# A graph layer: VectorE's first chunks among the splits of B, and the bias b0 added to A behind the edge loop

**Profiler page.** One profiled execution on the slowest core, in us unless ns is written; L12 is line 12 of the kernel. 1 busy time (PEld: TensorE's weight loads), 2 busy tenths in 40 slices (PEclk: granted clock), 3 DMA queues, 4 the chain that ended last, 5 costly groups with the idle time before them and its releaser, 6 DMA issues.

```text
span 1120.6 us, 19927 instructions
## 1 busy us (share of the span) xinstructions
PE 803.1 (72%) x5034; PEld 454.4 (41%) x5038; DVE 905.5 (81%) x2678; ACT 856.9 (76%) x1274; POOL 818.4 (73%) x835
## 2 busy tenths in 40 slices
PE   6505887787687785886867858868778688841597
PEld 6502444444343342443434425434334244420365
DVE  7599888888697896996978869969789699875474
ACT  4653988988599697896987969969879789810375
POOL 5577777777777777777777777777777777774772
PEclk9955998998899898998998989989989799975699
DMA  8619876877688676886886768768768687774353
GB/s 215 175 54 297 241 218 198 236 227 213 173 247 243 198 227 186 253 235 176 250 237 197 226 190 252 231 177 249 221 197 241 189 244 228 219 226 153 94 151 101
DMA packets 80055, 232.02 MB, mean 207 GB/s; under 512 B 19222, under 2 KB 39190, under 8 KB 66775
## 3 DMA queue, kind: packets, MB, share of 16 engines
q1 hardware_dynamic: 53047, 174.44, 49.1%
q0 software_dynamic: 26768, 56.54, 21.5%
q10 hardware_dynamic: 144, 0.13, 0.1%
HBM read 115.40 MB, written 115.65 MB: 206 GB/s over the span
## 4 chain that ended last, share of the span: by engine, by line
POOL 61%; issue 23%; DVE 7%; DMA 4%; PE 4%; ACT 0%; DVEq 0%; POOLq 0%; ACTq 0%; SPq 0%
POOL ring L500 57%; POOL ring L529 4%; DMA ring<-B_rows,src_t 2%; PE pM L722 2%; DVE ring L1116 2%; DVE edges L1029 1%; DVE oh_lo L1065 1%; DVE ring L1128 1%; DVE AB L1019 1%; PE pT L713 1%; DVE AB L1035 1%; DMA X<-x_dram 0%; ACT AB L553 0%; PE pO L873 0%; DVE oh_hi L1072 0%
## 5 line engine op out<-in xcount | busy, mean ns | idle before, releaser
L500 POOL DMA_INDIRECT ring<-B_rows,src_t x760 | 754.1, 992 | 243.0 <-issue 228.0
L790 PE MATMUL pM<-edges,AB 128*128 128x384 bf16 x2352 | 606.0, 341 | 0.0
L790 PE MATMUL pM<-edges,tiles 128*128 128x384 bf16 x1176 | 403.5, 343 | 208.9 <-DVE edges L1055 160.0
L608 ACT ACTIVATE edges<-w_both,tiles 128x384 bf16<-128x384 f32 x840 | 441.3, 601 | 109.3 <-PE pM L790 106.7
L1116 DVE SCALAR_TENSOR_TENSOR ring<-ring,drop 128x128 f32<-128x128 f32 x760 | 259.5, 341 | 97.7 <-DMA ring<-B_rows,src_t 66.6
L611 ACT ACTIVATE edges<-edges,ones 128x1920 bf16<-128x1920 bf16 x168 | 318.4, 1895 | 5.5
L790 PEld LDWEIGHTS pM<-edges,AB 128*128 128x128 bf16 x2352 | 238.8, 102 | 148.9 <-issue 28.0
L1128 DVE SCALAR_TENSOR_TENSOR ring<-ring,keep 128x128 f32<-128x128 f32 x832 | 285.2, 343 | 0.0
L790 PEld LDWEIGHTS pM<-edges,tiles 128*128 128x128 bf16 x1176 | 118.7, 101 | 357.2 <-DVE edges L1055 202.0
L1055 DVE TENSOR_SCALAR edges<-pT,tiles 128x384 bf16<-128x384 f32 x336 | 204.2, 608 | 36.3 <-issue 36.3
L1065 DVE TENSOR_TENSOR oh_lo<-pO,lo_b 128x512 bf16<-128x512 f32 x208 | 141.7, 681 | 19.1 <-PE pH L753 17.8
(11 more groups left out here) (144 smaller groups left out, 386.0 us busy)
## 6 DMA issues: line engine op xcount, KB each, us to landing
run_rows<-ring SPq DMA_DIRECT2D x103, 1024.0 KB, 5.1
ring<-edge_attr_dram SPq DMA_DIRECT2D x104, 448.0 KB
ring<-B_rows,src_t POOLq DMA_INDIRECT x760, 2.7
ring<-edge_attr_dram SPq DMA_DIRECT2D x104, 60.0 KB
X<-x_dram SPq DMA_DIRECT2D x6, 448.0 KB, 6.8
B_rows<-AB SPq DMA_DIRECT2D x6, 448.0 KB, 3.0
out_dram<-ring SPq DMA_DIRECT2D x7, 256.0 KB, 2.9
ring<-edge_attr_dram SPq DMA_DIRECT2D x73, 4.0 KB
```

Source lines behind the costliest of these rows:

```text
L500: pool.indirect_dma_start(gat[:, s, j, :], None, B_rows, bass.IndirectOffsetOnAxis(ap=src_t[:, k0 + j:k0 + j + 1], axis=0)).then_inc(signa ...
L608: ins = act.activation(oh_act[r][:, k, :], names_sb, ACT.Abs, bias=node_neg[:, t:t + 1])
L790: mm = pe.matmul(pGT[q], B_parts[part][:, t, :], hot, start=(t == 0 and part == 0), stop=(t == NT - 1 and part == 2))
```

**Timings so far.**

| what | before |
|---|---|
| median of 3 runs | 1120.83 us (1120.65 to 1122.8) |
| the profiled execution, its own time | 1122.29 us |
| span of the profile | 1120.6 us |
| busy: TensorE / VectorE / ScalarE / GpSimd | 803.1 / 905.5 / 856.9 / 818.4 us |
| gathers of L500: count, busy, mean of one | 760, 754.1 us, 992 ns |
| share of GpSimd's L500 in the chain that ended last | 57% |

**Reference program.**

```python
h = maximum(layernorm(x), 0)
msg = concat([h[dst], h[src] - h[dst]]) @ W.T + b0          # L0: per edge
x = x + relu(segment_max(msg, dst))                         # per node
h = maximum(layernorm(x), 0)
agg = segment_sum(edge_attr_128, dst)                       # L1: per node
model_in = concat([h, agg, u[0]])
x = x + (relu(relu(model_in @ W1 + b1) @ W2 + b2) @ W3 + b3)
```

**Change tried.** TensorE multiplies for the carry flags and for c1 ahead of A's products, and no longer spreads b0 there. ScalarE scales A behind its splits of B. VectorE's chunks of the first turn stand between the splits: chunk 0 behind the first subtraction, chunk 1 behind four groups, chunk 2 behind the rest, then the split of `b3`, then chunk 3. TensorE spreads b0 behind the loop, and VectorE adds it to A there. ScalarE waits for the split of `b3` before its first one-hots, and the split drops its third, unused subtraction.

```diff
@@ -280,6 +280,8 @@
         carry_turned = sem("carry_turned")
         run_ready = sem("run_ready")
         run_turned = sem("run_turned")
+        b0_spread = sem("b0_spread")
+        b3_ready = sem("b3_ready")
         fix_in = sem("fix_in")
         fix_ready = sem("fix_ready")
         fix_out = sem("fix_out")
@@ -570,11 +572,6 @@
             take_B(NG - 1)
 
 
-            for g in peeled(act, NG):
-                for h in range(2):
-                    take_scaled(g, h, a_ready, a_taken, slice(D, 2 * D), pM[:, 2 + h])
-
-
             def split1(g):
 
                 ts = slice(g * GROUP, (g + 1) * GROUP)
@@ -591,6 +588,10 @@
                 if g + 1 < NG:
                     split1(g + 1)
                 split2(g)
+
+            for g in peeled(act, NG):
+                for h in range(2):
+                    take_scaled(g, h, a_ready, a_taken, slice(D, 2 * D), pM[:, 2 + h])
 
             def take_picked(i, q):
 
@@ -613,6 +614,7 @@
 
             act.wait_ge(node_ready, 2)
             act.wait_ge(parts_ready, NG)
+            act.wait_ge(b3_ready, 1)
             for i, q in pe_loops(act):
                 act.wait_ge(names_ready, i - FIRST + 1)
                 act.activation(names_sb, names[q], ACT.Copy).then_inc(names_taken, 1)
@@ -733,18 +735,15 @@
                     product(g, h, pM[:, h], w0T[:, 0:D], b_ready, b_taken)
             pe.wait_ge(pe_src_picked, 1)
             pe.transpose(pO[0:PE_TILES, P:2 * P], pe_src, ident[:]).then_inc(pe_src_turned, 1)
+            pe.wait_ge(diag_ready, 1)
+            pe.matmul(pT[:, 1, 0:P], ones[:], diag[:], start=True, stop=True).then_inc(thr_ready, 1)
+            pe.wait_ge(w_in, 16 * 10)
+            pe.wait_ge(pe_src_set, 1)
+            pe.matmul(pO[:, 256:257], w1[:, 2, :], u_col[:], start=True, stop=True).then_inc(u_ready, 1)
             for g in range(NG):
                 for h in range(2):
                     product(g, h, pM[:, 2 + h], w0T[:, D:2 * D], a_ready, a_taken)
 
-            pe.wait_ge(w_in, 16 * 10)
-            pe.wait_ge(pe_src_set, 1)
-            pe.matmul(pO[:, 256:257], w1[:, 2, :], u_col[:], start=True, stop=True).then_inc(u_ready, 1)
-
-
-            pe.wait_ge(diag_ready, 1)
-            pe.matmul(pT[:, 1, 0:P], ones[:], diag[:], start=True, stop=True)
-            pe.matmul(pT[:, 1, P:2 * P], ones[0:1, :], b0_rows[0:1, :], start=True, stop=True).then_inc(thr_ready, 1)
 
 
             def histogram(i, s):
@@ -816,6 +815,7 @@
             pe.wait_ge(run_ready, 2)
             pe.transpose(pM[:, 0, 0:P], runT[:, 0, 0:P], ident[:])
             pe.transpose(pM[:, 0, P:2 * P], runT[:, 1, 0:P], ident[:]).then_inc(run_turned, 1)
+            pe.matmul(pT[:, 1, 0:P], ones[0:1, :], b0_rows[0:1, :], start=True, stop=True).then_inc(b0_spread, 1)
 
             pe.wait_ge(count_ready, 1)
             pe.matmul(pO[:, 0:NT], prefix_u[:], count[:], start=True, stop=True)
@@ -993,33 +993,10 @@
             dve.wait_ge(pe_src_turned, 1)
             dve.tensor_copy(pe_srcT, pO[0:PE_TILES, P:2 * P]).then_inc(pe_src_set, 1)
 
-            dve.wait_ge(u_ready, 1)
-            dve.tensor_tensor(c1_col[:], pO[:, 256:257], b1_col[:], ALU.add).then_inc(c1_ready, 1)
-
-            dve.wait_ge(w_in, 16 * 10)
-            dve.memset(b3_rows[:], 0.0).then_inc(dve_own, 1)
-            dve.memset(ones_b[:], 1.0).then_inc(dve_own, 1)
-            own += 2
-            for m in range(3):
-                dve.tensor_copy(b3_part[:], b3_f[:]).then_inc(dve_own, 1)
-                dve.wait_ge(dve_own, own + 1)
-                row = slice(32 * m, 32 * m + 1)
-                dve.tensor_copy(b3_rows[row, :], b3_part[row, :]).then_inc(dve_own, 1)
-                dve.tensor_tensor(b3_f[:], b3_f[:], b3_part[:], ALU.subtract).then_inc(dve_own, 1)
-                dve.wait_ge(dve_own, own + 3)
-                own += 3
-
             dve.wait_ge(thr_ready, 1)
             dve.tensor_copy(thr_row[:, 1, :], pT[:, 1, 0:P]).then_inc(dve_own, 1)
             dve.tensor_scalar(thr_row[:, 0, :], pT[:, 1, 0:P], 1.0, BIG, ALU.subtract, ALU.mult).then_inc(dve_own, 1)
             own += 2
-
-            dve.wait_ge(a_taken[0], NG)
-            dve.wait_ge(a_taken[1], NG)
-            dve.tensor_tensor(A, A, pT[:, 1, P:2 * P].rearrange("p (a d) -> p a d", a=1).to_broadcast([P, NT, D]),
-                              ALU.add).then_inc(dve_own, 1)
-            own += 1
-
 
             def split_rest(g):
                 ts = slice(g * GROUP, (g + 1) * GROUP)
@@ -1034,13 +1011,6 @@
                 dve.wait_ge(part2_ready, g + 1)
                 dve.tensor_tensor(B_parts[2][:, ts, :], rest[g % 2], B_parts[1][:, ts, :], ALU.subtract
                                   ).then_inc(parts_ready, 1)
-
-            dve.wait_ge(dve_own, own)
-            split_rest(0)
-            for g in range(NG):
-                if g + 1 < NG:
-                    split_rest(g + 1)
-                split3(g)
 
             def one_hot(i, q, m):
 
@@ -1134,7 +1104,43 @@
                         ins.then_inc(sum_done[s], 1)
                     beside(i, s, q, j)
 
-            for i in range(4):
+            dve.wait_ge(dve_own, own)
+            dve.wait_ge(u_ready, 1)
+            dve.tensor_tensor(c1_col[:], pO[:, 256:257], b1_col[:], ALU.add).then_inc(c1_ready, 1)
+
+            def b3_parts(own):
+
+                dve.wait_ge(w_in, 16 * 10)
+                dve.memset(b3_rows[:], 0.0).then_inc(dve_own, 1)
+                dve.memset(ones_b[:], 1.0).then_inc(dve_own, 1)
+                own += 2
+                for m in range(3):
+                    dve.tensor_copy(b3_part[:], b3_f[:]).then_inc(dve_own, 1)
+                    dve.wait_ge(dve_own, own + 1)
+                    row = slice(32 * m, 32 * m + 1)
+                    dve.tensor_copy(b3_rows[row, :], b3_part[row, :]).then_inc(dve_own, 1)
+                    own += 2
+                    if m < 2:
+                        dve.tensor_tensor(b3_f[:], b3_f[:], b3_part[:], ALU.subtract).then_inc(dve_own, 1)
+                        own += 1
+                    dve.wait_ge(dve_own, own)
+                dve.nop(nofuse=True).then_inc(b3_ready, 1)
+                return own
+
+            split_rest(0)
+            chunk(0, 0, 0)
+            for g in range(4):
+                split_rest(g + 1)
+                split3(g)
+            chunk(0, 1, 0)
+            for g in range(4, NG):
+                if g + 1 < NG:
+                    split_rest(g + 1)
+                split3(g)
+            chunk(0, 2, 0)
+            own = b3_parts(own)
+            chunk(0, 3, 0)
+            for i in range(1, 4):
                 for s in range(SLOTS):
                     chunk(i, s, i % 2)
             with dve.Fori(2, LOOPS // 2 - 1) as g:
@@ -1186,6 +1192,12 @@
 
 
 
+            dve.wait_ge(b0_spread, 1)
+            dve.tensor_tensor(A, A, pT[:, 1, 0:P].rearrange("p (a d) -> p a d", a=1).to_broadcast([P, NT, D]),
+                              ALU.add).then_inc(dve_own, 1)
+            own += 1
+            dve.wait_ge(dve_own, own)
+
             def own_before(g, h):
                 return own + (g * 2 + h) * 3
```

**Predicted.** The prediction took GpSimd's gathers to bound the kernel from the first gather to the edge loop's end. Removing one wait, 2.53 us less the usual 0.30, gave 1120.8 - 2.2 = 1118.5 us, rounded, between 1115.5 and 1121.3 us.

**Effect.** The kernel needs nearly the same time, 0.17% less.

| | median | runs | ratio to before, 95% interval |
|---|---|---|---|
| before | 1121.83 us (1119.03 to 1127.73) | 22 | 1 |
| after | 1120.12 us (1117.92 to 1122.5) | 22 | 0.9983 (0.9975 to 0.9992) |

By the ratio the change gains 1.9 us (0.9 to 2.8). The profiled execution of after took 1119.58 us, with a span of 1117.9 us.

What follows compares the result with a forecast made beforehand.

Steps and rivals of the forecast that it cites:

- GpSimd's wait: At the 33rd gather, all four slots full: the 2.53 us wait for VectorE's first chunk becomes 0.30, saving 2.2 us.
- VectorE's other saving: Ahead of the loop: about 20 us of earlier start and the 6.68 us addition gain nothing more.
- The sum: Whole kernel: 1120.8 us less 2.2 us for the one wait gives 1118.5 us, rounded.
- What is hidden: In the loop: scaling A after the splits brings first names near 91 us; VectorE's second-turn chunk gets rows about 90 anyway.
- GpSimd's lead: In the edge loop's second turn: GpSimd is a full turn ahead, so the later names stay hidden.
- The addition behind the loop: Before VectorE's first message: b0's 6.68 us addition fits into 10.10 us of idling, with about 3 us left.
- The way to the other side: Behind the loop: the addition lengthens five end gathers, costing 4.3 us, giving 1122.9 us; slower by over 0.2% had chance 0.08.

Runs made afterwards that it cites:

- a kernel with VectorE late but no wait: Kernel before with b0 spread and added behind the loop, plus one VectorE copy (about 4.1 us) ahead of its splits: 1120.16 us against 1122.52, ratio 0.9972.

**Why the prediction was right, and where its sum was too short.**

**GpSimd's wait: right, and the cause that the runs show; its share is open.** The prediction took GpSimd as what paces the kernel and said that it would lose only one wait, 2.53 us less the usual 0.30, by getting its first slot back early: from 1120.8 us to 1118.5 (its own subtraction gives 1118.6). Measured were 1.9 us of gain (ratio 0.9983, 0.9975 to 0.9992), from 1121.83 us to 1120.12, and the longest wait of GpSimd for VectorE in the edge loop fell from 2.53 to 0.30 us. The main cause of the gain that the runs show is the end of this wait, and three kernels show it. With nothing but the first chunk moved ahead of the splits, the wait vanished and 2.2 us were gained (0.6 to 3.8); with nothing but b0's addition moved behind the loop, it vanished and 4.7 and 4.6 us were gained, in two timings. With VectorE held back by 13.4 us in the kernel before, the wait grew to 17.65 us and the kernel took 13.8 us more. (A copy of 6.55 us ahead of the first chunk of the kernel after cost nothing, but VectorE made it up in its own waits, and took the slot's last maximum at 52.4 us, as without it.)

**"VectorE's other saving buys nothing more": not settled.** Starting its chunks 33.5 us earlier gains no more than starting them 7.2 us earlier: side by side the whole change and b0's move alone took 1119.08 and 1117.76 us, against 1122.58 before. That much was right. But kernels without the wait gained from 1.9 to 4.7 us, and the change itself 4.3 us in a second timing (ratio 0.9962, 0.9949 to 0.9976), so up to some 2 us may come from elsewhere. The candidate is in the traces: the 96 gathers behind the 32nd took 126.8 us before and 123.8 after. Over all nine traces they took longer where VectorE was busier in that stretch: 123.3 to 124.4 us with VectorE busy 100.8 to 105.7 us, 124.7 with 109.7, and 125.5 to 126.8 with 111.2 to 112.1. Against the trace of before, each of the seven traces without the wait gained more in this stretch (1.2 to 3.5 us) than ahead of it, where the 33rd gather came 0.5 to 1.8 us sooner after the first. Against it stands that elsewhere in the loop, too, 96 gathers in a row took from 122.3 to 125.7 us in these traces, and a kernel with VectorE late but no wait took 124.7 us there and gained 3.1 us (1.2 to 4.9), which decides nothing. It stays a candidate, and how much of the 1.9 us is the wait's stays open.

**The sum left a term out.** The prediction counted the wait as if the gathers ahead of it kept their lengths. They didn't: beside the interleaved splits the first 32 gathers took 36.10 us instead of 34.84, so the 33rd came 0.96 us sooner after the first one, and not 2.2. In the kernel before, a long gather ahead of the wait cost nothing, since VectorE ended the wait whatever the gathers took (held back by 13.4 us, it let the first 32 gathers finish sooner, in 32.65 us, and only the wait grew); once the wait was gone, each one counted. In the profiled execution the shorter gathers behind made up for it. So the total came out near the forecast by two terms that the prediction didn't have, of opposite sign: the mechanism was right, and that the size agreed so well is luck.

**What is hidden: right, by another wait than the one named.** The names that ScalarE needs for its first one-hots were forecast near 91 us, with A's scaling now behind the splits, and came at 92.9. VectorE's wait in the second turn was not theirs, though: it stood 9.84 us for TensorE's count of the first turn, which starts behind the same scaling of A. The last maximum of its first chunk in the second turn ended at 106.3 us, some 17 us before GpSimd came to its third turn (123.3 us), so the forecast that GpSimd's lead covers this held.

**The addition behind the loop: right.** b0's addition took 6.68 us in a gap that had been 10.10 us; 3.57 us of waiting were left, against the 3 forecast. **The way to the other side, that this addition would lengthen the gathers beside it and cost 4.3 us, did not come:** the gathers of the row ends beside the addition kept their 0.95 us.

**What to carry to other kernels.**

Look for the engine that never rests and count only its waits: here VectorE started over 30 us earlier, and the one wait of GpSimd that this could remove was worth 2.2 us at most; a single moved chunk or a single moved addition removes it as well. A wait also hides whatever lengthens the work ahead of it, so when it is removed, price that work again beside its new neighbours. And before judging a fifth of a per cent, repeat it beside a second kernel: the same change measured 1.9 and 4.3 us.

**What the runs showed of the hardware that was not expected.**

A gather that GpSimd issues while VectorE subtracts two tensors in SBUF can be lengthened until behind the subtraction's end. In the trace of after, the five gathers that took 1.69 to 1.96 us ahead of the loop's second turn each ended 0.81 to 0.83 us behind the end of a subtraction; in the kernel with chunk 0 alone moved, one that began 0.1 us ahead of two subtractions of together 2.08 us took 3.01 us and ended 0.83 us behind the second. Not every gather beside a subtraction is: the four of after that began 0.01 to 0.03 us behind the start of one took 0.94 us, and there the subtraction was the longer one, 1.13 to 1.15 us instead of 1.08 or 1.09 in the three that have a row of their own. Beside VectorE's addition of a PSUM tensor to one in SBUF (6.68 us) and its copy from PSUM (6.55 us) the gathers kept 0.94 to 0.95 us. The Trainium skill, page "SBUF — State Buffer", section "Who interferes with whom", says that an instruction of VectorE with two SBUF inputs contends with one of GpSimd that reads SBUF, and calls the shared pair of ports an exclusive lock, while an instruction of VectorE with at most one SBUF input, outside the modes with two ports, does not contend; the 1.70 us beside a subtraction and the 0.94 us beside the addition agree with both. The same section says that a probe did not show `tensor_tensor` stalling DMA; here the indirect DMA issued by GpSimd took up to 3.01 us behind it, and for these gathers the measurement decides.
